# Attention stage of a fused LayerNorm, head-attention and mixture-of-experts kernel: the two softmax windows interleaved, and the Q projection issued ahead of the router's index work

### What is the reference?

```python
def _layernorm(x, axis=-1, eps=1e-5):
    m = jnp.mean(x, axis=axis, keepdims=True)
    v = jnp.var(x, axis=axis, keepdims=True)
    return (x - m) / jnp.sqrt(v + eps)
...
x = L0_attn_x                      # [8, 4096, 1024] float32
xn = _layernorm(x, axis=-1)
# attention over the 16 heads of one token (D_LATENT = 256, Dh = 64)
q = xn @ Wq + bq
kv = (xn @ Wdown + bdown) @ Wup + bup
q = q.reshape(B, T, H, Dh)
k, v = jnp.split(kv.reshape(B, T, H, 2 * Dh), 2, axis=-1)
q = apply_rope(q); k = apply_rope(k)
att = jnp.einsum('bthd,btgd->bthg', q, k) / jnp.sqrt(jnp.float32(Dh))
att = jax.nn.softmax(att, axis=-1)
out = jnp.einsum('bthg,btgd->bthd', att, v).reshape(B, T, D) @ Wout + bout
# experts: the best of 8 per token, weighted with its probability
logits = jnp.einsum('bsd,ed->bse', xn, router_w) + router_b
probs = jax.nn.softmax(logits, axis=-1)
weights = jnp.max(probs, axis=-1)
top1 = jnp.argmax(probs, axis=-1)
y_all = jnp.einsum('bsd,eod->bseo', xn, expert_w) + expert_b
y = jnp.take_along_axis(y_all, top1[:, :, None, None], axis=2)[:, :, 0, :]
x = x + out + y * weights[:, :, None]
```

### Which lines change?

The Q projection's matmuls move ahead of the router's index transposes (`prepA`) and the broadcast of the expert weights (`prepB`). In the attention, TensorE's order becomes V transposes 0, scores 0, V transposes 1, scores 1, then the products with V of window 0 (now in `psb`) and of window 1 (in `psa`); `vst` is doubled for it, and ScalarE's order follows. VectorE writes the normalised probabilities straight into the diagonal blocks of `pdiag` in four operations of 32 partitions each, in place of one operation into `pn32` and four ScalarE copies. The index constants of the setup move from `outsb` to `y_f`, through which the weights are staged, and the first weight load waits for them. The last stage of a tile has one more drain. Left out of the diff below: the old place of `prepA` and `prepB`, the renamed columns of the constants, and the second window's output copies and products, which are as the first's on `psa`.

```diff
@@ -14,10 +14,10 @@
 TOK = 256
 NT = T_ALL // TOK
 
-T_SLOTS = ['xnT', 'router', 'prepA', 'prepB', 'q', 'lat', 'kv0', 'kv1', 'kv2', 'kv3',
-           'vT0', 'qk0', 'av0', 'vT1', 'qk1', 'av1', 'wout', 'expert', 'yT']
+T_SLOTS = ['xnT', 'router', 'q', 'prepA', 'prepB', 'lat', 'kv0', 'kv1', 'kv2', 'kv3',
+           'vT0', 'qk0', 'vT1', 'qk1', 'av0', 'av1', 'wout', 'expert', 'yT']
 S_SLOTS = ['rinv', 'apply', 'den', 'qev', 'latev', 'kv0ev', 'kv1ev', 'kv2ev', 'kv3ev',
-           'vst0', 'extr0', 'exp0', 'sca0', 'of0', 'vst1', 'extr1', 'exp1', 'sca1', 'of1']
+           'vst0', 'extr0', 'vst1', 'exp0', 'extr1', 'exp1', 'of0', 'of1']
 V_SLOTS = ['stats', 'negb', 'xnev', 'lgev', 'router', 'indwev', 'mrep', 'qkb', 'vb',
            'xe0', 'xe1', 'sm0', 'sct0', 'pav0', 'sm1', 'sct1', 'pav1', 'yev', 'yadd']
 T_PER, S_PER, V_PER = len(T_SLOTS), len(S_SLOTS), len(V_SLOTS)
@@ -92,10 +92,9 @@
         qoct = e(nc.sbuf_tensor("qoct", [128, 4096], BF16))
         koct = e(nc.sbuf_tensor("koct", [128, 4096], BF16))
         vdm = e(nc.sbuf_tensor("vdm", [64, 4096], BF16))
-        vst = e(nc.sbuf_tensor("vst", [128, 2048], BF16))
+        vst = e(nc.sbuf_tensor("vst", [128, 4096], BF16))
         p32 = e(nc.sbuf_tensor("p32", [128, 512], F32))
         pex32 = e(nc.sbuf_tensor("pex32", [128, 512], F32))
...
@@ -111,10 +110,10 @@
...
         wstage = y_f
-        irow = outsb[:, 0:128]
+        irow = y_f[:, 1024:1152]
...
@@ -159,11 +158,11 @@
                         allow_small_or_imprecise_dtypes=True).then_inc(smG, 1)
             gpsimd.iota(iota16[:], [[1, 8]], channel_multiplier=0, base=16,
                         allow_small_or_imprecise_dtypes=True).then_inc(smG, 1)
-            gpsimd.iota(outsb[0:2, 128:256], [[1, 8], [0, 16]], channel_multiplier=0,
+            gpsimd.iota(y_f[0:2, 1152:1280], [[1, 8], [0, 16]], channel_multiplier=0,
                         allow_small_or_imprecise_dtypes=True).then_inc(smG, 1)
-            gpsimd.iota(outsb[0:2, 256:384], [[1, 4], [0, 32]], channel_multiplier=0,
+            gpsimd.iota(y_f[0:2, 1280:1408], [[1, 4], [0, 32]], channel_multiplier=0,
...
@@ -417,16 +416,20 @@
                     vector.drain()
                     vector.reciprocal(out=r16[:], in_=s16[:])
                     vector.drain()
-                    r3 = r16[:].unsqueeze(2).broadcast_to([128, 16, 32])
-                    vector.tensor_tensor(out=re(pn32[:], "p (o c) -> p o c", c=32),
-                                         in0=re(pex32[:], "p (o c) -> p o c", c=32),
-                                         in1=r3, op=ALU.mult)
+                    for a in range(4):
+                        srcn = re(pex32[32 * a:32 * a + 32, :], "p (o c) -> p o c", c=32)
+                        r3 = r16[32 * a:32 * a + 32, :].unsqueeze(2)
+                        dstn = re(pdiag[32 * a:32 * a + 32, :], "p (o x) -> p o x",
+                                  x=128)[:, :, 32 * a:32 * a + 32]
+                        vector.tensor_tensor(out=dstn, in0=srcn,
+                                             in1=r3.broadcast_to([32, 16, 32]),
+                                             op=ALU.mult)
                     vector.drain()
                     vinc()
-                    vector.wait_ge(smS, sv(i, 'sca%d' % w))
-                    if not (i == 0 and w == 0):
-                        pw, pi = ('av0', i) if w == 1 else ('av1', i - 1)
-                        vector.wait_ge(smT, tv(pi, pw))
+                    if w == 1:
+                        vector.wait_ge(smT, tv(i, 'av0'))
+                    elif i > 0:
+                        vector.wait_ge(smT, tv(i - 1, 'av1'))
                     vector.transpose(out=pav[:], in_=pdiag[:])
                     vector.drain()
                     vinc()
@@ -459,6 +462,7 @@
                                          in0=psa[:, 1024 * g:1024 * (g + 1)],
                                          in1=x_t[:, xo + 1024 * g:xo + 1024 * (g + 1)],
                                          op=ALU.add)
+                vector.drain()
                 vinc()
             assert cV[0] == P0_V + nt * V_PER, cV[0]
 
@@ -544,41 +548,65 @@
                                   gg=16)[:, :, :, 8 * (r - 2):8 * (r - 2) + 8]
                         scalar.copy(out=dstv, in_=srcv)
                     sinc()
-                for w in range(2):
-                    scalar.wait_ge(smT, tv(i, 'vT%d' % w))
-                    srcv = re(psa_bf[:, 0:1024], "p (o d) -> p o d", d=64).unsqueeze(2)
-                    dstv = re(vst[:], "p (o hl d) -> p o hl d", hl=2, d=64)
-                    scalar.copy(out=dstv, in_=srcv.broadcast_to([128, 16, 2, 64]))
-                    sinc()
-                    scalar.wait_ge(smT, tv(i, 'qk%d' % w))
+                scalar.wait_ge(smT, tv(i, 'vT0'))
+                if i > 0:
+                    scalar.wait_ge(smT, tv(i - 1, 'av0'))
+                srcv = re(psa_bf[:, 0:1024], "p (o d) -> p o d", d=64).unsqueeze(2)
+                dstv = re(vst[:, 0:2048], "p (o hl d) -> p o hl d", hl=2, d=64)
+                scalar.copy(out=dstv, in_=srcv.broadcast_to([128, 16, 2, 64]))
+                sinc()
+                scalar.wait_ge(smT, tv(i, 'qk0'))
+                for a in range(4):
+                    srca = re(psa[32 * a:32 * a + 32, :], "p (o x) -> p o x",
+                              x=128)[:, :, 32 * a:32 * a + 32]
+                    dsta = re(p32[32 * a:32 * a + 32, :], "p (o c) -> p o c", c=32)
+                    scalar.copy(out=dsta, in_=srca)
+                sinc()
+                scalar.wait_ge(smT, tv(i, 'vT1'))
+                if i > 0:
+                    scalar.wait_ge(smT, tv(i - 1, 'av1'))
+                srcv = re(psa_bf[:, 0:1024], "p (o d) -> p o d", d=64).unsqueeze(2)
+                dstv = re(vst[:, 2048:4096], "p (o hl d) -> p o hl d", hl=2, d=64)
+                scalar.copy(out=dstv, in_=srcv.broadcast_to([128, 16, 2, 64]))
+                sinc()
+                scalar.wait_ge(smV, vv(i, 'sm0'))
+                scalar.activation(out=pex32[:], in_=p32[:], func=AF.Exp)
+                sinc(scalar.drain())
+                scalar.wait_ge(smT, tv(i, 'qk1'))
+                for a in range(4):
+                    srca = re(psa[32 * a:32 * a + 32, :], "p (o x) -> p o x",
+                              x=128)[:, :, 32 * a:32 * a + 32]
+                    dsta = re(p32[32 * a:32 * a + 32, :], "p (o c) -> p o c", c=32)
+                    scalar.copy(out=dsta, in_=srca)
+                sinc()
+                scalar.wait_ge(smV, vv(i, 'sm1'))
+                scalar.wait_ge(smV, vv(i, 'sct0'))
+                scalar.activation(out=pex32[:], in_=p32[:], func=AF.Exp)
+                sinc(scalar.drain())
+                scalar.wait_ge(smT, tv(i, 'av0'))
+                if i > 0:
+                    scalar.wait_ge(smT, tv(i - 1, 'wout'))
+                for hl in range(2):
                     for a in range(4):
-                        srca = re(psa[32 * a:32 * a + 32, :], "p (o x) -> p o x",
-                                  x=128)[:, :, 32 * a:32 * a + 32]
-                        dsta = re(p32[32 * a:32 * a + 32, :], "p (o c) -> p o c", c=32)
-                        scalar.copy(out=dsta, in_=srca)
-                    sinc()
-                    scalar.wait_ge(smV, vv(i, 'sm%d' % w))
-                    sinc(scalar.activation(out=pex32[:], in_=p32[:], func=AF.Exp))
-                    scalar.wait_ge(smV, vv(i, 'sct%d' % w))
+                        srco = re(psb[64 * hl:64 * hl + 64, :],
+                                  "p (aa ol jl cc two) -> p two aa cc ol jl",
+                                  ol=16, jl=2, cc=8, two=2)[:, hl, a]
+                        dsto = re(o_f[64 * hl:64 * hl + 64, :],
+                                  "p (cc ww ol aa jl) -> p ww aa cc ol jl",
+                                  ww=2, ol=16, aa=4, jl=2)[:, 0, a]
+                        scalar.copy(out=dsto, in_=srco)
+                sinc()
...
@@ -673,6 +687,20 @@
                                                    1024 * k + 128 * (m + 1)],
                                            rhs=xnf[:, 256 * k:256 * (k + 1)],
                                            start=(k == 0), stop=(k == 7))
+                tinc(li)
+                tensor.wait_ge(smV, vv(i, 'router'))
+                for g in range(2):
+                    li = tensor.transpose(out=psa_bf[0:8, 3072 + 128 * g:
+                                                     3072 + 128 * (g + 1)],
+                                          in_=indw_t[:, 8 * g:8 * g + 8],
+                                          identity=idbf[:])
+                tinc(li)
+                tensor.wait_ge(smV, vv(i, 'indwev'))
+                tensor.wait_ge(smV, vv(i, 'lgev'))
+                for ex in range(8):
+                    li = tensor.matmul(out=psa[:, 256 * ex:256 * (ex + 1)],
+                                       lhsT=unit[:, 128 * ex:128 * (ex + 1)],
```

(127 more changed lines are left out.)

4 lines of the change are left out of this document (1 added, 3 removed).

### What does the profiler show before the change?

The page is one execution under the profiler, slowest core; times in us unless marked ns, Lnnn a source line. Parts: engine busy times, 40 slices in busy tenths (PEclk is TensorE's granted clock), DMA queues, the critical chain, the costliest instruction groups (busy, mean ns, idle before and its releaser), DMA issues.

```text
span 3556.3 us, 38363 instructions; the slowest of 8 cores (3531.6 to 3556.3 us)
## 1 busy us (share of the span) xinstructions
PE 1932.5 (54%) x16558; PEld 1574.3 (44%) x16558; DVE 795.8 (22%) x945; ACT 636.5 (18%) x898; POOL 35.0 (1%) x74
## 2 busy tenths in 40 slices
PE   0111447384756657473847556474748475564647
PEld 0111336263644536362735445363636364453526
DVE  2111222212121222222131222222221312222221
ACT  0111230302121120303021121203030211212030
POOL 0000000000000000000000000000000000000000
PEclk9755668586867768685868677676859586776859
DMA  4444405050412314050503223050505032230404
GB/s 154 143 164 158 150 1 213 1 194 20 149 65 95 119 48 166 1 213 0 181 33 130 84 77 136 24 190 1 213 1 190 24 139 74 73 141 22 181 1 154
DMA packets 42363, 366.41 MB, mean 103 GB/s; under 512 B 5059, under 2 KB 6083, under 8 KB 24532
## 3 DMA queue, kind: packets, MB, share of 16 engines
q1 hardware_dynamic: 32980, 330.40, 25.4%
q0 software_dynamic: 9216, 33.56, 2.9%
HBM read 330.39 MB, written 33.55 MB: 102 GB/s over the span
## 4 chain that ended last, share of the span: by engine, by line
PE 44%; DMA 19%; DVE 12%; ACT 10%; ACTq 7%; issue 4%; DVEq 3%; SPq 1%; POOL 0%; POOLq 0%
DMA exbuf<-exscratch 12%; PE psb L753 9%; PE psa L753 8%; ACTq L471 7%; PE psb L692 6%; DMA y_f<-exw 5%; PE psb L671 4%; PE psa L649 3%; PE psb L736 3%; DVEq L198 2%; DVE pav L430 2%; PE psa L736 2%; PE psa L715 2%; ACT vst L551 2%; ACT koct L540 2%
## 5 line engine op out<-in xcount | busy, mean ns | idle before, releaser
L753 PE MATMUL psb<-xe,exbuf 128*128 128x256 bf16 x4096 | 482.4, 277 | 93.8 <-DMA exbuf<-exscratch 93.5
L753 PEld LDWEIGHTS psb<-xe,exbuf 128*128 128x128 bf16 x4096 | 400.8, 99 | 167.5 <-issue 113.7
L753 PE MATMUL psa<-xe,exbuf 128*128 128x256 bf16 x4096 | 468.1, 273 | 0.0
L753 PEld LDWEIGHTS psa<-xe,exbuf 128*128 128x128 bf16 x4096 | 400.8, 98 | 46.4
L439 DVE TENSOR_TENSOR xe<-xnf,mrep 128x2048 bf16<-128x2048 bf16 x96 | 117.6, 1225 | 907.7 <-PE psa L753 907.7
L692 PE MATMUL psb<-lat,wup_sb 128*128 128x256 bf16 x1024 | 203.1, 382 | 176.6 <-ACTq L471 176.6
L723 PE MATMUL psa<-pav,vst 32*128 32x32 bf16 x2048 | 22.0, 188 | 412.5 <-DVEq L198 412.5
L492 ACT ACTIVATE lnv<-mv,epsc 128x2 f32<-128x2 f32 x16 | 4.8, 300 | 1324.4 <-DVEq L198 1324.4
L692 PEld LDWEIGHTS psb<-lat,wup_sb 128*128 128x128 bf16 x1024 | 131.3, 132 | 245.6 <-issue 198.4
L723 PEld LDWEIGHTS psa<-pav,vst 32*128 32x128 bf16 x2048 | 19.5, 100 | 420.1 <-issue 420.1
L623 PE MATMUL psa<-idbf,exbuf 128*128 128x128 bf16 x512 | 48.3, 275 | 264.1 <-DVE exbuf L281 259.8
(11 more groups left out here) (119 smaller groups left out, 1820.8 us busy)
## 6 DMA issues: line engine op xcount, KB each, us to landing
exbuf<-exscratch SPq DMA_DIRECT2D x128, 2048.0 KB, 8.4
y_f<-exw SPq DMA_DIRECT2D x64, 512.0 KB
x_t<-x POOLq DMA_DIRECT2D x32, 512.0 KB, 6.1
exscratch<-exbuf SPq DMA_DIRECT2D x8, 2048.0 KB, 8.8
out<-outsb POOLq DMA_DIRECT2D x32, 512.0 KB, 7.0
y_f<-wq SPq DMA_DIRECT2D x8, 512.0 KB
y_f<-wo SPq DMA_DIRECT2D x8, 512.0 KB
y_f<-wup SPq DMA_DIRECT2D x2, 1024.0 KB
```

Of the source, the lines that this page charges most:

```text
L753: li = tensor.matmul(out=pout(m), lhsT=exbuf[:, eb + 1024 * k + 128 * m: eb + 1024 * k + 128 * (m + 1)], rhs=xe[:, xb + 256 * k:xb + 256 * ...
```

### How long did it take before?

| | value |
|---|---|
| time, median of 2 runs | 3589.14 us (3563.82 to 3614.47) |
| the profiled execution: time | 3557.88 us |
| the profiled execution: span of its slowest core | 3556.3 us |
| spans of the 8 cores | 3531.6 to 3556.3 us |
| TensorE matmul busy | 1932.5 us (54%) |
| VectorE busy | 795.8 us (22%) |
| ScalarE busy | 636.5 us (18%) |
| bytes moved by DMA, mean rate | 366.41 MB, 103 GB/s |

### What happened to the run time?

The kernel now needs 7.2% less time.

The kernel after took 3306.51 us (median of 11 runs, 3297.27 to 3315.84), the kernel before 3566.48 us (median of 10 runs, 3552.52 to 3627.89). The ratio is 0.9282, 95% interval 0.9262 to 0.9301. The profiled executions took 3557.88 and 3315.29 us, 243 us apart; the spans of the 8 cores have a mean of 3543.9 us before and 3296.7 us after, 247 us apart.

What follows compares the result with a forecast made beforehand. No engine is the bound; a tile is one chain of handoffs between TensorE, VectorE and ScalarE. 16 x 15.6 - 7 = 243 us off 3589 us gives 3346 us, off 3558 us 3315 us; 3332 us taken, range 3285 to 3395 us.

Steps and rivals of the forecast that it cites:

- The tile's sum: Each of 16 tiles: projection 4.0 us and attention 11.6 us shorter, 15.6 us together.
- Attention: Attention stage of each tile: 11.3 - 0.9 + 1.5 - 0.3 for drains = 11.6 us shorter.
- The idle time: Attention: VectorE's 11.32 us idle between the first window's transpose and the second window's mask addition goes, 11.3 us a tile.
- the wait of the first exponential for the second window's V copy: Attention, ScalarE: the first softmax's exponential will wait about 0.9 us for the second V copy, a loss each tile.
- the extra drains: Attention: 0.3 us a tile taken off the gain for drains.
- the direct write: Attention, normalisation's start to transpose: 3.55 us becomes 2.8 us with four VectorE pieces of about 0.65 us, twice 0.75 us less.
- The projection: Projection stage of each tile: 3.6 + 3.0 - 2.6 = 4.0 us shorter.
- the wait for the router's arithmetic: Projection: TensorE's 3.60 us idle before the index transposes, waiting for VectorE, is filled by the Q matmuls.
- the hold-up by Q's eviction: Projection, ScalarE: Q's 4.88 us eviction delayed the latent eviction about 3 us; transposes, broadcast and latent matmuls now run under it.
- the new wait for the copy of the expert masks: Projection: the mask copy before the latent matmuls joins the chain, 2.29 us and its handoff, 2.6 us lost a tile.
- The preparation: Before the tiles: the first weight load waits for VectorE's setup until about 11 us, about 7 us lost once.
- The way to no gain: Expert loads of the cores collide more; 2.5 us more on six loads a tile returns 240 us, ending about 3575 us.

### Why was the prediction right?

The time was forecast at 3332 us within 3285 to 3395 us, and the gain at 243 us; the kernel took 3306.5 us, ratio 0.928 to the kernel before.

**The main cause is the overlap of the two attention windows.** Before, VectorE stood idle for 11.32 us between the first window's transpose and the second window's mask addition, while V product, output copies, V transposes, scores and their extraction were handed back and forth for the second window to begin. After, it is 0.23 us. With all else of the change kept and the windows in series, attention took 41.70 us a tile in place of 31.71 us and the kernel 3472.6 us in place of 3306.5 us: 166 us of the gain (160 us by the ratios to the kernel before). It is not a matter of less work on ScalarE: with the scatter copies put back on ScalarE attention took 1.07 us more a tile, and with the first window's output copies done twice it stayed at 31.72 us.

**The tile's sum, 15.6 us forecast, was 15.7 us in the traced executions. That it came so close is in part luck.** Attention gained 0.5 us less than forecast, the K/V stage gained 0.9 us that were not forecast, and within the projection two terms that were left out nearly cancel two that were put too low.

- Attention was forecast 11.6 us shorter and got 11.1 us shorter. The idle time (11.3 us forecast, 11.32 - 0.23 = 11.1 us measured), the wait of the first exponential for the second window's V copy (0.9 us forecast, 0.8 us more than before measured) and the extra drains (0.3 us forecast, with no row behind it; about 0.25 us is left over in the measured sum) were right. The mis-sized term is the direct write, in which VectorE puts the probabilities into the diagonal blocks itself and ScalarE's scatter copies fall away: 0.75 us a window was forecast from 2.8 us for the step from the normalisation's start to the transpose (3.55 us before), and the step took 3.01 us, so 0.54 us a window; alone on the kernel before it gave 1.10 us a tile. The four 32-partition pieces don't overlap: they were put at 0.65 us each and took 2.77 us together, 0.69 us a piece, and the transpose starts 0.24 us later. The chain of waits of the kernel after shows them one behind the other (the second piece stands in this view as a wait of the engine's sequencer, "DVEq L427"):

```profile
1924.42 0.68 DVE pdiag L424
1925.10 0.69 DVEq L427
1925.81 0.68 DVE pdiag L424
1926.51 0.69 DVE pdiag L424
```

  while the four statistics operations on 128 partitions, 0.69 us each, start 0.60 us apart in the same kernel:

```profile
1846.70 0.69 DVE L289 BATCH_NORM_STATS2 stats<-x_t 128x6 f32<-128x512 f32 x1 [0.24 <-issue]
...
1847.31 0.68 DVE L291 BATCH_NORM_STATS2 stats<-x_t 128x6 f32<-128x512 f32 x1
1847.90 0.68 DVE L289 BATCH_NORM_STATS2 stats<-x_t 128x6 f32<-128x512 f32 x1
```

  The Trainium skill, "VectorE: DVE Perf Modes", section "Two Vector instructions with no wait between them", says that a VectorE instruction whose operands start in another group of 32 partitions than the last one's starts only when all earlier ones have finished. By that rule the trace agrees: 0.70 us from start to start where the group changes ((1926.51 - 1924.42) / 3), 0.60 us where it doesn't.

- The projection was forecast 4.0 us shorter and got 3.9 us shorter (22.28 to 18.36 us), but the terms were not all there. Forecast were: 3.6 us for the wait for the router's arithmetic, 3.0 us for the hold-up by Q's eviction, and 2.6 us back for the new wait for the copy of the expert masks. Means over all cores and tiles give 3.7, 3.3 and 2.6 us. Left out was what the new order does to TensorE's clock: the latent matmuls, now behind 2.6 us of idle time, took 3.35 us in place of 1.91 us (mean granted clock 0.54 in place of 1.00), 1.4 us more, and likewise 3.3 to 3.4 us in all five traced kernels with Q ahead and 1.91 us in all three without; the broadcast matmuls, now with 0.64 us of idle time between them and Q's matmuls and index transposes, took 1.03 us in place of 1.86 us (1.00 in place of 0.50), and with the index transposes 0.9 us less. So 3.7 + 3.3 - 2.6 - 1.4 + 0.9 = 3.9 us: the 0.5 us left out and the 0.4 us by which the first two terms were too low nearly cancel. The latent matmuls of one tile before, and the first K/V matmuls of that tile and of one after:

```profile
2013.95 1.91 PE L680 MATMUL psa<-xnf,wdn_sb 128*128 128x256 bf16 x16
...
2020.42 3.57 PE L692 MATMUL psb<-lat,wup_sb 128*128 128x256 bf16 x16 [4.56 <-ACTq L471]
```

```profile
1888.13 3.54 PE L720 MATMUL psb<-lat,wup_sb 128*128 128x256 bf16 x16 [1.21 <-ACTq L475]
```

- The K/V stage wasn't in the forecast and got 0.9 us shorter. With Q alone moved ahead it took 23.27 us, with Q alone put back 24.01 us, so it comes from the projection's order. Rows of one tile, the K/V stage of the kernel before and of the kernel after (stretch, length, busy time of the engines, granted clock):

```profile
core 4: us, PE busy (x) PEld busy (x) DVE busy (x) ACT busy (x) POOL busy (x), PEclk, DMA share, GB/s
...
2020.42:2044.89 24.47, 13.21 (x64) 8.44 (x65) 6.98 (x4) 7.45 (x4) 0.00 (x0) 0.57 0.00 1
```

```profile
core 5: us, PE busy (x) PEld busy (x) DVE busy (x) ACT busy (x) POOL busy (x), PEclk, DMA share, GB/s
...
1888.13:1911.64 23.51, 12.23 (x65) 8.02 (x65) 6.98 (x4) 7.45 (x4) 0.00 (x0) 0.65 0.00 1
```

  VectorE and ScalarE are busy for the same time, TensorE 1.0 us less, and the stage is 1.0 us shorter; the granted clock is 0.65 in place of 0.57 (means of all tiles and cores: 0.67 and 0.64). Before, TensorE had been idle for 4.56 us ahead of the first K/V matmul, after for 1.21 us. That this idle time is what moves the clock was not tried by itself.

**The preparation was forecast 7 us longer and got 3.3 us longer.** The term was mis-sized. The forecast let the first load leave at about 11 us and land 6.82 us later. It left at 10.98 us in place of 1.06 us, and the first conversion came at 16.9 us in place of 11.0 us: 5.9 us later. The next loads then landed sooner: the waits for them were 4.98 and 4.99 us in the core shown, against 6.82 and 5.90 us before; why was not tried. In the five traces with the wait the preparation took 413.0 to 416.6 us, in the three without it 409.7 to 410.6 us, so the cost is 2 to 7 us once, 5 us by the means.

**The way to no gain didn't occur.** It was that shorter tiles make the cores' expert loads, 2 MB each, collide and give the whole gain back. The expert stage took 63.06 us before and 63.08 us after, while the mean rate rose from 103 to 111 GB/s; the loads landed in 8.4 us (median) before and 8.5 us after.

**The time came out 26 us below the 3332 us taken.** The forecast set out between 3589 us, the median of two runs of the kernel before, and 3558 us in the profiled execution; with ten runs the median is 3566 us, and 243 us less is 3323 us: 9 us are the base. The other 17 us are gain beyond the 243 us: 4 us are in the mean spans of the traced pair (247 us apart), and 11 us more in those of the other executions: over twelve of each kernel the mean spans are 3547.6 and 3289.4 us, 258 us apart. The last 2 us are left to the medians. If the preparation cost them 3.3 us too, that is about 16.3 us a tile in place of the 15.7 us of the traces; in which stage the difference lies is not shown. It is not scatter of the slowest core, which lay on average 13 us above the mean span before and 16 us after.

### What carries over to other kernels?

Where engines take turns and none is the bound (here the busiest worked for 54% of the span), look for the longest idle time between two independent pieces of the same work, and ask which buffer makes the second wait for the first: here one PSUM tensor and one SBUF tile held back 10 us of every tile. Work taken off an engine pays only by the part of it that is on the chain: taking 5 us of scatter copies a tile off ScalarE was worth 1.1 us, and 2.4 us of copies added beside the chain cost the stage nothing. Price a short group of matmuls at the clock of the place it moves to: behind a new wait 16 of them took 3.57 us in place of 1.91 us in the tile shown, and soon behind a long group 8 took 1.03 us in place of 1.86 us.

### What was not expected of the hardware?

The granted clock is only ever 0.5 or 1.0 in the traces of the kernel before and the kernel after. Summed over the cores, the time at 1.0 is the same before and after (12.12 and 12.14 ms), and the time at 0.5 fell from 15.24 to 13.21 ms, 254 us a core: all that the change took away was time at the lower level. (The first 121 to 132 us of each core have no record of the clock.) The Trainium skill, "TensorE: Matmul & The Clock Gate", section "What's actually happening", names these two levels, 1.2 and 2.4 GHz, and these two traces agree. Its section "Seeing it yourself" tells of a third, 13/16, that takes a whole die when three of its cores run dense matmuls. Here all eight cores run the expert stage with a mean granted clock of 0.99 in these two traces, without that level. It does stand in one other trace, that of the kernel after with the scatter put back on ScalarE: 0.8125 is recorded on cores 4 and 5 between 0.62 and 0.78 ms and on cores 6 and 7 between 3.00 and 3.15 ms, 82 to 101 us on each, and on no core of the other die. One expert stage on each of the four ran through it and took 68.5 to 70.2 us, where the mean is 63.2 us. Part of core 5's:

```profile
core 5: us, PE busy (x) PEld busy (x) DVE busy (x) ACT busy (x) POOL busy (x), PEclk, DMA share, GB/s
696.00:766.00 70.00, 68.85 (x520) 55.91 (x518) 7.36 (x6) 0.00 (x0) 0.00 (x0) 0.81 0.56 211
```

So the level does occur, but it came on two cores of the die at a time and in one trace of eight; what brings it on here stays open.

The output projection, in which nothing was changed, took between 11.90 and 12.58 us a tile in the eight kernels, with mean granted clocks of 0.73 to 0.78, the longest at the lowest clock and the shortest at the highest. The moment in it at which the clock rises differs from kernel to kernel, and it blurs differences of half a microsecond a tile: in the run with the direct write alone it took back half of what the attention gained. Which property of the order ahead sets that moment stays open.

The Trainium skill, "Perfetto Trace Analysis", section "Identifying Performance Opportunities", says that improving a kernel generally means improving its most-contended engine, the one with the highest occupancy. Here that would be TensorE, at 54%, but its work stayed as it was (1933 us before, 1935 us after), and the kernel got 7% faster with VectorE busier by 65 us. What the same page advises under "Optimization Strategy", to find the gaps on an engine and what they wait for, fits this case: the 11.32 us are such a gap, on VectorE.
